# Steady pipeline steps as counted loops, and small VectorE writes ahead of five waiting instructions

### What is the reference?

```python
x = x + jnp.tanh(g_xattn[0]) * _L0_xattn_ref(_layernorm(x), itok, ctx, ctx, ctx)
x = x + jnp.tanh(g_ffn[0]) * _L0_ffn_ref(_layernorm(x), Wr, br, Wd, bd, Wu, bu)

# _L0_xattn_ref: E = 4 experts of 512 x 512, each token has one
expert_ids = jnp.minimum(jnp.clip(token_ids, 0, VOCAB - 1) // (VOCAB // E), E - 1)
for e in range(E):
    g = silu(einsum('bsd,fd->bsf', h, Wg[e]))
    u = einsum('bsd,fd->bsf', h, Wu[e])
    out = where((expert_ids == e)[..., None], einsum('bsf,df->bsd', g * u, Wd[e]), out)

# _L0_ffn_ref: E = 8, rank R = 16, top K = 2
gates = softmax(einsum('btd,de->bte', x, Wr) + br + bonus)
topk_vals, topk_idx = top_k(gates, K)          # normalised to sum 1, spread to w
h = relu(einsum('btd,edr->betr', x, Wd) + bd)
out = einsum('bte,betd->btd', w, einsum('betr,erd->betd', h, Wu) + bu)
```

### Which lines change?

`pipeline` used to write out every remaining step. Now it groups successive steps that hold the same parts, none of them at its first tile or pair, and puts each group of two or more in a loop whose body is two steps; the odd one is written out ahead of it. On TensorE this gives one loop of five passes (steps 8 to 17), on ScalarE one of three (8 to 13) and one of one pass (15 and 16), on VectorE two of two passes (9 to 12 and 14 to 17). In a loop, wait values and columns follow from the loop's register. VectorE also gets five writes of one column of zeros, each between the waits and the instruction that had followed them: ahead of both BATCH_NORM_STATS, both BATCH_NORM_AGGREGATE and the MAX8. They stand in every step, in a loop or not.

```diff
--- before.py
+++ after.py
@@ -199,6 +199,7 @@
         top8 = sb("top8", [P, 8])
         arg8 = sb("arg8", [P, 8], u32)
         arg8f = sb("arg8f", [P, 8])
+        gate_cell = sb("gate_cell", [P, 5])
         gap = sb("gap", [P, 1])
         half_tanh = sb("half_tanh", [P, 1])
         half_first = sb("half_first", [P, EF])
@@ -309,10 +310,28 @@
 
             return 0 <= i + off < n
 
-        def pipeline(step, first, pairs, tiles):
-
-            for i in range(first, max(NP - min(pairs), T - min(tiles))):
-                step(i, i)
+        def pipeline(eng, step, first, pairs, tiles):
+
+            def work(i):
+
+                return ([(some(NP, off, i), i + off == 0) for off in pairs]
+                        + [(some(T, off, i), i + off == 0) for off in tiles])
+
+            end = max(NP - min(pairs), T - min(tiles))
+            while first < end:
+                last = first + 1
+                while last < end and work(last) == work(first):
+                    last += 1
+                if last == first + 1:
+                    step(first, first)
+                else:
+                    odd = (last - first) % 2
+                    if odd:
+                        step(first, first)
+                    with eng.Fori(0, (last - first) // 2) as n:
+                        step(n * 2 + (first + odd), first)
+                        step(n * 2 + (first + odd + 1), first)
+                first = last
 
         def col(k):
             return bass.ds(k, 1)
@@ -706,7 +725,7 @@
             pe.wait_ge(s_ffn_w, 1)
             step(6, 6)
             pe.wait_ge(s_ffn_w, 2)
-            pipeline(step, 7, (-1, 0, 1), (-2 - LATE, -3 - LATE, -4 - LATE))
+            pipeline(pe, step, 7, (-1, 0, 1), (-2 - LATE, -3 - LATE, -4 - LATE))
 
 
         @block.scalar
@@ -835,7 +854,7 @@
             step(3, 3)
             step(4, 4)
             ffn_high_parts()
-            pipeline(step, 5, (-1, 0, 1, 2), (2, -2 - LATE, -3 - LATE, -4 - LATE))
+            pipeline(act, step, 5, (-1, 0, 1, 2), (2, -2 - LATE, -3 - LATE, -4 - LATE))
 
 
         @block.vector
@@ -1025,6 +1044,10 @@
                 v.scalar_tensor_tensor(bu3[low, :], bu_nat[low, :], s_ffn[low, 1:2], bu3[low, :],
                                        ALU.mult, ALU.subtract).then_inc(s_ffn_w, 1)
 
+            def gate(n):
+
+                v.memset(gate_cell[:, n:n + 1], 0.0)
+
             def statistics1(k):
 
                 if isinstance(k, int) and k == 0:
@@ -1032,9 +1055,11 @@
                 else:
                     dve.wait_ge(x_in, k + 1)
                 wait_last(dve, aggr1, k)
+                gate(0)
                 v.bn_stats(st1[:, :], xs[:, col(k), :].rearrange("p o d -> p (o d)")).then_inc(stats1, 1)
                 dve.wait_ge(stats1, k + 1)
                 wait_last(dve, rstd1, k)
+                gate(1)
                 v.bn_aggr(mv1[:, :], st1[:, :]).then_inc(aggr1, 1)
 
             def product(k):
@@ -1066,9 +1091,11 @@
 
                 dve.wait_ge(x1_done, k + 1 + LATE)
                 wait_last(dve, aggr2, k)
+                gate(2)
                 v.bn_stats(st2[:, :], flat(x1[:, col(k), :])).then_inc(stats2, 1)
                 dve.wait_ge(stats2, k + 1)
                 wait_last(dve, rstd2, k)
+                gate(3)
                 v.bn_aggr(mv2[:, :], st2[:, :]).then_inc(aggr2, 1)
 
             def pT_low(k):
@@ -1111,6 +1138,7 @@
                 if some(T, -3 - LATE, i0):
                     k = i - 3 - LATE
                     dve.wait_ge(hid_done, k + 1)
+                    gate(4)
                     v.max(top8[:, :], hid[:, ER:HC]).then_inc(top_done, 1)
                     dve.wait_ge(top_done, k + 1)
                     wait_last(dve, mix_done, k)
@@ -1205,7 +1233,7 @@
             ffn_low_parts()
             step(5, 5)
             ffn_out_low_parts()
-            pipeline(step, 6, (-1, 0, 1), (3, -1 - LATE, -2 - LATE, -3 - LATE, -4 - LATE))
+            pipeline(dve, step, 6, (-1, 0, 1), (3, -1 - LATE, -2 - LATE, -3 - LATE, -4 - LATE))
 
 
 # ---- launch: one core; inputs and outputs as the reference has them ----
```

### What does the profiler show before the change?

The page is one execution under the profiler, slowest core; times in us unless marked ns, Lnnn a source line. Parts: engine busy times, 40 slices in busy tenths (PEclk is TensorE's granted clock), DMA queues, the critical chain, the costliest instruction groups (busy, mean ns, idle before and its releaser), DMA issues.

```text
span 199.3 us, 4097 instructions
## 1 busy us (share of the span) xinstructions
PE 172.8 (87%) x1074; PEld 104.6 (52%) x1074; DVE 154.9 (78%) x442; ACT 112.6 (56%) x223; POOL 100.1 (50%) x246
## 2 busy tenths in 40 slices
PE   1666896999996989999999999999999999986550
PEld 1654473655553546656566565665656756443310
DVE  4859696697668798898988989777877878768740
ACT  2596589984485373574735747357474572526300
POOL 4477855507444374565735637326154261535551
PEclk9999999999999999999999999999999999999985
DMA  4937692100310101102011010110110101101121
GB/s 148 379 124 245 216 210 82 49 7 2 105 18 36 56 0 53 58 0 107 3 53 53 3 53 2 56 54 0 58 53 2 56 0 53 53 3 53 54 105 53
DMA packets 6789, 13.51 MB, mean 68 GB/s; under 512 B 2392, under 2 KB 2520, under 8 KB 6768
## 3 DMA queue, kind: packets, MB, share of 16 engines
q0 software_dynamic: 2560, 8.39, 12.6%
q1 hardware_dynamic: 4208, 4.86, 7.4%
HBM read 9.06 MB, written 4.19 MB: 66 GB/s over the span
## 4 chain that ended last, share of the span: by engine, by line
PE 67%; POOL 7%; DMA 7%; DVE 7%; issue 6%; ACT 2%; SPq 1%; POOLq 1%; DVEq 0%
PE ps_y L584 8%; PE ps_y L586 8%; PE ps_y L585 8%; PE ps_a L584 7%; PE ps_a L586 7%; PE ps_a L585 6%; PE ps_pT L605 4%; DMA xs<-in_x_dram,rows_of 4%; PE ps_h2T L666 3%; PE ps_hT L658 3%; DMA bu_nat<-in_L_ffn_bu_dram 3%; POOL hot_slot L413 2%; POOL xs L420 2%; PE ps_hid L615 1%; PE ps_hid L613 1%
## 5 line engine op out<-in xcount | busy, mean ns | idle before, releaser
L437 POOL TENSOR_SCALAR ve<-mv 128x1 f32<-128x1 f32 x32 | 7.6, 238 | 60.0 <-DVE mv L1072 50.4
L777 ACT ACTIVATE h<-xs,mrs,rs 128x512 f32<-128x512 f32 x16 | 21.0, 1312 | 19.4 <-POOL mrs L439 19.4
L764 ACT ACTIVATE pT_hi<-ps_pT 128x512 f16<-128x512 f32 x19 | 11.3, 593 | 36.1 <-PE ps_pT L605 36.1
L584 PE MATMUL ps_y<-w_hi,pT_hi 128*128 x76 | 28.8, 379 | 2.3 <-DVE w_lo L933 1.5
L584 PE MATMUL ps_a<-w_hi,hT_hi 128*128 x76 | 29.6, 389 | 0.7 <-DVE hT_lo L1049 0.6
L585 PE MATMUL ps_a<-w_lo,hT_hi 128*128 x76 | 29.5, 389 | 0.0
L586 PE MATMUL ps_a<-w_hi,hT_lo 128*128 x76 | 29.3, 386 | 0.0
L585 PE MATMUL ps_y<-w_lo,pT_hi 128*128 x76 | 28.8, 379 | 0.0
L586 PE MATMUL ps_y<-w_hi,pT_lo 128*128 x76 | 28.8, 379 | 0.0
L1061 DVE SCALAR_TENSOR_TENSOR xs<-ps_y,y_t,xs 128x512 f32 x19 | 14.3, 750 | 12.1 <-PE ps_y L586 11.4
L438 POOL TENSOR_TENSOR rs<-ve,neg_half 128x1 f32<-128x1 f32 x32 | 19.5, 609 | 2.7
(11 more groups left out here) (205 smaller groups left out, 418.0 us busy)
## 6 DMA issues: line engine op xcount, KB each, us to landing
w_nat<-in_ctx_dram SPq DMA_DIRECT2D x4, 1024.0 KB, 8.0
xs<-in_x_dram,rows_of POOLq DMA_INDIRECT x16, 3.5
wd_nat<-in_L_ffn_Wd_dram SPq DMA_DIRECT2D x1, 256.0 KB
wu_nat<-in_L_ffn_Wu_dram SPq DMA_DIRECT2D x1, 256.0 KB
out_dram<-xs,rows_of POOLq DMA_INDIRECT x16, 2.9
b_in<-in_L_ffn_bd_dram SPq DMA_DIRECT2D x1, 64.0 KB
bu_nat<-in_L_ffn_bu_dram SPq DMA_DIRECT2D x3, 16.0 KB
tok_i<-in_itok_BxS_dram SPq DMA_DIRECT2D x1, 8.0 KB, 1.6
```

What stands on the lines that cost most here:

```text
L584: mm(ps[:, :], lhs_hi[:, kc, :], hi, start=(kc == 0), stop=False)
L777: a(h2[:, :, :], x1[:, col(k), :].rearrange("p o (q c) -> p c (o q)", c=KC), ACT.Identity, bias=mrs[:, 1, col(k)], scale=rs[:, 1, col(k)]) ...
```

### How fast was the old version?

| | |
|---|---|
| time, median of three runs (range) | 201.21 us (201.06 to 201.47) |
| profiled execution: its time / its span | 201.06 us / 199.3 us |
| mean granted TensorE clock | 0.984 |
| TensorE matmul busy | 172.8 us, 87% |
| VectorE busy | 154.9 us, 78%, 442 instructions |
| ScalarE busy | 112.6 us, 56% |
| GpSimd busy | 100.1 us, 50% |
| chain that ended last | TensorE 67%, GpSimd 7%, DMA 7%, VectorE 7%, issue 6%, ScalarE 2% |

### What was expected?

TensorE was taken to bound the kernel from about 76 to 175 us. To 201.21 us the forecast added 0.8 (writes, drain), 0.3 (writes, filling) and 0.9 (loops): 203.2 us, range 201.1 to 207.0 us.

### What happened to the run time?

The edit cost 0.85% of the run time.

The changed kernel takes 203.25 us (median of 20 runs, 202.56 to 205.52) against 201.42 us of the kernel before (20 runs, 200.52 to 204.21) beside it. The ratio is 1.0085 with a 95% interval of 1.006 to 1.0109: slower by 0.9%. The profiled execution took 203.54 us, its span is 201.4 us.

What follows compares the result with a forecast made beforehand.

Steps and rivals of the forecast that it cites:

- What is added costs nothing until it exceeds the room: In full pipeline steps TensorE is busy all 8.30 us, so loops and writes cost nothing within the room around it.
- the load of the normalised tile: Second normalisation ends 0.31 us before TensorE loads it; two writes, 0.18 us, on the way there were to fit barely.
- the wait ahead of the addition: VectorE waits 0.44 us before adding the second product; five writes, 0.45 us, were set against it and 0.85 us idle.
- The writes cost 0.8 us in the drain and 0.3 us while filling: Zero writes on VectorE, 0.09 us each: 0.8 us for the last three tiles, 0.3 us in the filling steps.
- The loops cost 0.9 us in all: Register instructions and branches of five passes on TensorE, four on ScalarE, four on VectorE were to add 0.9 us.
- Every looped step loses 0.4 us, 206 to 207 us: Slower case: register work lengthens each hand-over, ten looped steps lose 0.4 us each, giving 206 to 207 us.
- The way to the other side, 200.2 us,: Faster case: everything fits the slack and shorter code removes a 1.0 us issue wait; about 200.2 us; chance of faster 0.10.

### Why was the prediction right, and why its parts were not?

**The total was right by luck: two errors cancelled.** 203.2 us was forecast and 203.25 us measured, against 201.42 us before, so 1.83 us were added. The sum put 1.1 us on the zero writes and 0.9 us on the loops. The writes cost nothing that shows, and the loops cost 1.90 us in the steps that they cover.

**The main cause** is the register work that the looped steps need for their wait values and columns, on VectorE and ScalarE together. It lengthens a closed round of dependent work from one addition of the second product to the next, through VectorE, GpSimd and ScalarE, beyond the 8.29 us that TensorE needs for a step. From the addition of pair 6's second product to that of pair 18 it is 95.80 us before and 97.70 us after. With the same zero writes it is 95.79 us with all steps written out, 95.79 us with TensorE's loop alone, 95.80 us with ScalarE's alone, 96.63 us with VectorE's alone, and 97.36 us with those of ScalarE and VectorE. With VectorE's branches taken out of the last one and its register work kept, it is still 97.08 us. On ScalarE the second normalisation starts 0.51 to 0.59 us after its factors in the steps that take their indices from registers. In its loop of one pass, which has a branch but no register work ahead of the normalisation, it starts 0.30 us after them, as before.

**"What is added costs nothing until it exceeds the room"** was right, and is the mechanism itself. ScalarE's loops delay the second normalisation by some 0.2 to 0.3 us and cost nothing alone, since the addition waited 0.44 us for TensorE before and with ScalarE's loops alone still starts every 8.29 us. With VectorE's loops beside them the room is gone, and the same delay costs 0.73 us. But the prediction looked for the room in two places one by one, the load of the normalised tile and the wait ahead of the addition, and didn't add up the round that joins them.

**"The writes cost 0.8 us in the drain and 0.3 us while filling"** failed. The estimate of 0.09 us net for each was too high. A write records 0.06 us, and where its step is written out it hides: the statistics begin 0.79 us after the addition with it and without it. The kernel with the writes alone took 200.89 us, a ratio of 0.9972 (0.9938 to 1.0005). The changed kernel's profile does show 0.81 us more behind the last addition of the second product (16.06 against 15.25 us), which looks like the forecast 0.8 us and isn't: up to the last but one low-rank addition it is 11.24 against 11.18 us, and the rest goes with the granted clock, which fell to the lower level at 190.8 us, against 193.1 us before. A kernel with the same writes and a loop on TensorE alone took 14.96 us there. Only in a looped step is there 0.13 us more ahead of the statistics, where the register work for their operand comes between the write and them.

**"The loops cost 0.9 us in all"** had the right sign and was mis-sized: 1.90 us in the looped stretch. The reason given for the small size, that TensorE has work queued and the others have room, held for TensorE and ScalarE alone, whose loops changed nothing by themselves, though TensorE's adds 0.34 us when the other two engines are late too. It did not hold for VectorE, nor for VectorE and ScalarE together. The count of turns was also the wrong measure: a turn shows as one late instruction. After the first turn on VectorE the write ahead of MAX8 starts 0.58 us after the hidden addition begins (110.30 to 110.88 us), against 0.34 us where there is no branch (118.81 to 119.15 us), and the kernel without VectorE's branches got back only 0.28 us. The Trainium skill ("Advanced Engine Details and Errata", section "Control Flow Timing") gives about 108 ns for a compare-and-branch. The four on VectorE record 50 to 72 ns here, so the record is shorter than that and the late start behind it longer.

**"Every looped step loses 0.4 us, 206 to 207 us"** didn't come about: the first looped step lost nothing and the others 0.09 to 0.32 us each.

**The way to the other side, 200.2 us,** rested on an issue wait of 1.0 us that shorter code would remove. The loops didn't remove it, and couldn't: it stands in the last router step, behind the last addition of the second product, where nothing is in a loop. Before and after:

```profile
190.14 0.27 DVE L1141 SCALAR_TENSOR_TENSOR w<-half_dif,half_tanh,half_sum 128x8 f32<-128x8 f32 x1 [1.03 <-issue]
...
191.54 0.27 DVE L1169 SCALAR_TENSOR_TENSOR w<-half_dif,half_tanh,half_sum 128x8 f32<-128x8 f32 x1 [1.03 <-issue]
```

For the same reason it was no measure of a turn of a loop, for which the prediction used it as a bound.

**Not settled.** Four kernels that share the writes with the changed one but not its loss (the writes alone, and with TensorE's loop, ScalarE's, VectorE's) had ratios of 0.9972, 0.9973, 0.9976 and 1.0026, where 1.000 was the least expected of the first three; their intervals reach 1.000. Their addition of pair 6 came at 82.77 to 83.24 us, against 83.93 us in the one trace of the kernel before. Whether the writes gain something while the pipeline fills wasn't tried with more profiles. No kernel had loops without the writes, so what the writes do inside a looped step, cost or gain, is not shown. And TensorE's 0.34 us beside the other loops is located but not tested: 0.27 us of it lie where TensorE waits 0.39 us for its own sequencer behind a turn of its loop.

### What carries over to other kernels?

Before rolling a pipeline into loops, follow one round of dependent work through all engines and compare its length with the bottleneck's step; sum the register work of every engine on it, since delays that are free one by one are paid together. On VectorE, place register loads beside a long instruction that the path needs anyway, not ahead of one that must start at once: with two loads moved so, the kernel took 214.81 us in place of 203.25 us. When a total agrees with its forecast, run the parts alone before believing the sum.

### What did the runs show of the hardware?

- Register loads don't run as far ahead of VectorE's instructions as I had expected. With two loads placed ahead of the product, each about 0.3 us with 0.2 us of register work behind it, the product began 1.39 us after `silu` was ready, and the kernel took 214.81 us, a ratio of 1.0646. The Trainium skill ("Advanced Engine Details and Errata", section "Sequencer Loop") says that a control instruction starts executing in the sequencer's microcode and that other engine instructions can be read and queued meanwhile. In this place no such overlap shows: nothing behind the loads ran until they were through.
- A 128x1 write on VectorE records 0.06 us, and five of them in each step, all written out, left the steps at 8.29 us.
- The time behind the last addition varied without the change. To the last scatter's start it was 15.25 us before, 16.06 us after, and 16.03, 14.96 and 15.07 us in the kernels with the writes alone, with TensorE's loop, and with those of ScalarE and VectorE. It was short where the granted clock fell 13.4 us or later after the last addition (13.4, 13.9 and 13.6 us), and long where it fell 9.7 or 11.1 us after it. The last matmuls of 512 columns record 0.63 us after, where the page's granted clock reads 5 tenths (the lower of the two levels, 1.2 GHz), and 0.38 us in the full steps, where it is 1.00 (2.4 GHz).
